# A softmax attention layer with PV grouped over two key steps, maxima over 128x1024, and the turn of the maxima on VectorE

### What is the reference?

```python
q, k, v = proj(Wq, bq), proj(Wk, bk), proj(Wv, bv)      # (B, 16, 1024, 16)
q, k = _apply_rope(q, sin2, cos2), _apply_rope(k, sin2, cos2)
attn = jnp.einsum('bhqd,bhkd->bhqk', q, k) * scale
attn = jax.nn.softmax(attn, axis=-1)
out = jnp.einsum('bhqk,bhkd->bhqd', attn, v)
x = _layernorm(x + out @ Wo + bo)
gu = jnp.einsum('bsd,hd->bsh', x, ternary_quant(w_gate_up))
h = jax.nn.silu(gate) * up
x = _layernorm(x + jnp.einsum('bsh,dh->bsd', rms_norm(h), ternary_quant(w_proj)))
```

### What does the change do?

PV is issued in every second step for the two steps behind it, eight matmuls together, and reads from a ring of 16 probability tiles. The ring's second half lies over buffers of the prologue. The maxima are taken by one VectorE reduction over two PSUM banks (128x1024), which also negates, and two such tiles alternate where three tiles of one bank did. In an even step the two wide tiles are filled behind the first and the second L519; in an odd step behind the first and the third. The maxima are turned by a VectorE block transpose (32x32 blocks), and four DMAs in place of one put them under the q stack; the transpose on TensorE and the copy on ScalarE are gone. The ternary magnitudes stand at other places of VectorE's list. The lines that are left out move tiles to other banks and count semaphores anew.

```diff
 TILES = 2 * 2 * ST
-MAG_AT = (3, 5, 7, 9)
-INVERT_AT = (3, 8, 13)
+MAG_AT = (2, 4, 5, 6)
+INVERT_AT = (2, 4, 6)
...
-        early = sb("early", [P, NCH * KT * CH + 2 * S], F32)
+        part01 = early[:, NCH * KT * CH + 2 * S:].bitcast(BF16)
...
+        ring = [*(probs[:, n, :] for n in range(8)),
+                *(early[:, NCH * KT * CH + n * CH:NCH * KT * CH + (n + 1) * CH] for n in range(8))]
...
+        nmT = sb("nmT", [P, 2, 32], BF16)
+        negm32 = sb("negm", [P, 2, 32], BF16)
+        negm = negm32[:, :, 0:MROWS * ST].rearrange("p h (r t) -> p h r t", r=MROWS)
...
-        scoresT = [bank(n) for n in range(5)]
-        scores = [bank(3 + n) for n in range(3)]
-        pv = bank(6)
-        turn = bank(7).bitcast(BF16)[0:MROWS * ST, 0:P]
-        projected = [bank(0), bank(1), bank(2), bank(6)]
+        scoresT = [bank(n) for n in (0, 1, 2, 4, 5)]
+        scores = [psum[:, 4:6, :], psum[:, 6:8, :]]
+        pv = bank(3)
+        projected = [bank(n) for n in range(4)]
...
             if isinstance(i, int) and i == 0:
-                return range(5 * s - FIRST_STEP, min(5 * s + 5 - FIRST_STEP, TILES))
+                return range(2 * (5 * s // 2) - FIRST_STEP, 2 * (5 * (s + 1) // 2) - FIRST_STEP)
...
         def pv_place(i, s):
 
 
-            if isinstance(i, int) and i >= PAIRS - 1:
-                return 2 if i < PAIRS else 3
-            return 2 if s % HALF == 1 else 1
-
-        def turn_slot(i, h):
-
-
-            if isinstance(i, int) and i == 0:
-                return (6, 2)[h]
-            return (5, 1)[h]
+            if s % 2:
+                return None
+            return 3 if isinstance(i, int) and i == PAIRS else 2
+
+        def max_place(s, w):
+
+            return w if s % 2 == 0 or w == 2 else 2 * w
...
-                after(rows_copied, n + 1)
-                sp.dma_start(qst[KROWS:KROWS + MROWS, k, h, :], nmT[:, h]).then_inc(mrow[h], 16)
+                after(negmT, n + 1)
+                for g in range(4):
+                    dst = qst[KROWS:KROWS + MROWS, k, h, :].rearrange("r (t g q) -> r t g q", g=4, q=32)[:, :, g, :]
+                    sp.dma_start(dst, nmT[32 * g:32 * g + MROWS * ST, h]).then_inc(mrow[h], 16)
...
-                ge(pe, sc_used, TILES * i + (TILES + m - tile_before(m) + 1))
-                pe.matmul(scores[turn_of(m)], qst[0:KROWS, kk, h, t * P:(t + 1) * P],
-                          kst[0:KROWS, kk, h, half * CH:(half + 1) * CH], start=True, stop=True).then_inc(sc_ready, 1)
-
-            def turn_negm(n, h):
-
-                pe.wait_ge(negm_ready, n + 1)
-                ge(pe, rows_copied, n)
-                pe.transpose(turn, negm[:, h].rearrange("p r t -> p (r t)"), eyeb[:]).then_inc(negmT, 1)
+                if half == 0:
+                    ge(pe, sc_used, 2 * ST * i + (2 * ST + w - 1))
+                mm = pe.matmul(scores[w % 2][:, half, :], qst[0:KROWS, kk, h, t * P:(t + 1) * P],
+                               kst[0:KROWS, kk, h, half * CH:(half + 1) * CH], start=True, stop=True)
+                if half == 1:
+                    mm.then_inc(sc_ready, 1)
...
             def values(i, k, s):
 
-                there = heads(i, s)
-                pe.wait_ge(exp_done, tile_count(i, 4 * s + 2 * there[-1][0] + 1))
-                if s == 0 and exists(i):
+                pe.wait_ge(exp_done, tile_count(i, 4 * s + 2 * heads(i, s)[-1][0] + 1))
+                if s == 1 and exists(i):
                     pe.wait_ge(vst_ready, i + 1)
-                if s % HALF == 0 and exists(i):
+                if s % HALF == 1 and exists(i):
                     ge(pe, o_ready, 2 * i - 1 + s // HALF)
-                for h, d, key in there:
-                    for c in range(2):
-                        g = 2 * h + c
-                        mm = pe.matmul(pv[32 * g:32 * g + 32, :], vst[:, (k + d) % 2, key, h, :],
-                                       probs[:, (4 * s + g) % 8, :], start=(key == 0), stop=(key == ST - 1))
+                for ss in (s - 1, s):
+                    for h, d, key in heads(i, ss):
+                        for c in range(2):
+                            g = 2 * h + c
+                            mm = pe.matmul(pv[32 * g:32 * g + 32, :], vst[:, (k + d) % 2, key, h, :],
+                                           ring[(4 * ss + g) % 16], start=(key == 0), stop=(key == ST - 1))
                 mm.then_inc(pv_done, 1)
...
-                        for m in due[len(due) * g // 4:len(due) * (g + 1) // 4]:
-                            max_scores(i, k, m, at)
+                        for w in range(len(due) // 2):
+                            if max_place(s, w) == g:
+                                max_scores(i, k, due[2 * w], at)
+                                max_scores(i, k, due[2 * w + 1], at)
                         if g == pv_place(i, s):
                             if s > 0:
                                 values(i, k, s - 1)
                             elif exists(i - 1):
                                 values(i - 1, (k - 1) % BUFS, ST - 1)
-                    if s == turn_slot(i, 1) and exists(i):
-                        turn_negm(2 * i + 1, 1)
-                    if s == turn_slot(i, 0) and exists(i + 1):
-                        turn_negm(2 * i + 2, 0)
...
-            def copy_rows(i, h):
-
-                act.wait_ge(negmT, 2 * i + (h + 1))
-                ge(act, mrow[h], 16 * i)
-                act.activation(nmT[:, h], turn, ACT.Copy).then_inc(rows_copied, 1)
...
-                    ge(act, pv_done, ST * i + (s - 1))
+                    ge(act, pv_done, HALF * i + (s // 2 - 1))
+                    if isinstance(i, int) and i == 0 and s == 2:
+                        for m in range(2):
+                            act.wait_ge(stored[m], 64)
                     for m in [4 * s + 2 * h + c for h, _, _ in heads(i, s) for c in range(2)]:
                         act.wait_ge(scT_ready, tile_count(i, m))
-                        act.activation(probs[:, m % 8, :], scoresT[bank_of(i, m)], ACT.Exp, scale=SCALE
+                        act.activation(ring[m % 16], scoresT[bank_of(i, m)], ACT.Exp, scale=SCALE
                                        ).then_inc(exp_done, 1)
...
             def reduce(n, h, first, last):
 
+                if first == 0:
+                    ge(dve, negm_ready, n - 1)
                 for c in range(first, last):
-                    m = c + h * (TILES // 2)
-                    dve.wait_ge(sc_ready, 2 * ST * n + (c + 1))
-                    dve.tensor_reduce(mx[:, h, c // 2, c % 2:c % 2 + 1], scores[turn_of(m)], AX_X, ALU.max
-                                      ).then_inc(sc_used, 1)
+                    dve.wait_ge(sc_ready, ST * n + (c + 1))
+                    dve.tensor_reduce(nm[:, h, c:c + 1], scores[c % 2], AX_XY, ALU.max, negate=True).then_inc(sc_used, 1)
-            def negate_max(n, h):
-                dve.wait_ge(sc_used, 2 * ST * n + 2 * ST)
-                ge(dve, negm_ready, n - 1)
-                dve.tensor_reduce(nm[:, h, :], mx[:, h], AX_X, ALU.max, negate=True).then_inc(nm_ready, 1)
+            def turn_negm(i, h):
+
+                dve.wait_ge(negm_ready, 2 * i + (h + 1))
+                ge(dve, mrow[h], 64 * i)
+                dve.transpose(nmT[:, h], negm32[:, h]).then_inc(negmT, 1)
...
-            reduce(0, 0, 0, 3)
+            reduce(0, 0, 0, 2)
             less_high(PROJ - 1)
-            reduce(0, 0, 3, 2 * ST)
-            negate_max(0, 0)
-            reduce(1, 1, 0, 2 * ST)
+            reduce(0, 0, 2, ST)
+            reduce(1, 1, 0, 2)
+            turn_negm(0, 0)
+            reduce(1, 1, 2, ST)
...
-                    for c in range(2 * ST):
+                    for c in range(ST):
                         reduce(2 * i + 2, 0, c, c + 1)
                         if c == 1:
-                            negate_max(2 * i + 1, 1)
+                            turn_negm(i, 1)
                         if ternary and c in MAG_AT:
                             magnitudes(i - 1, MAG_AT.index(c))
                         if isinstance(i, int) and i == LOOP_STEPS + 1 and c in INVERT_AT:
                             invert_sums(INVERT_AT.index(c))
                     reduce(2 * i + 3, 1, 0, 2)
-                    negate_max(2 * i + 2, 0)
-                    reduce(2 * i + 3, 1, 2, 2 * ST)
+                    turn_negm(i + 1, 0)
+                    reduce(2 * i + 3, 1, 2, ST)
                 elif exists(i):
-                    negate_max(2 * i + 1, 1)
+                    turn_negm(i, 1)
...
             def split_max(n, h):
 
-                after(nm_ready, n + 1)
+                after(sc_used, ST * n + ST)
                 after(negmT, n - 1)
```

More of the change, by code:

```diff
@@ L29 @@
 ACT = mybir.ActivationFunctionType
+AX_XY = mybir.AxisListType.XY
 AX_X = mybir.AxisListType.X
@@ L87, in ge @@
                 eng.wait_ge(s, value)
-        early = sb("early", [P, NCH * KT * CH + 2 * S], F32)
```

(64 more changed lines are left out.)

### Where does the old version spend its time?

The page is one execution under the profiler, slowest core; times in us unless marked ns, Lnnn a source line. Parts: engine busy times, 40 slices in busy tenths (PEclk is TensorE's granted clock), DMA queues, the critical chain, the costliest instruction groups (busy, mean ns, idle before and its releaser), DMA issues.

```text
span 585.7 us, 12061 instructions
## 1 busy us (share of the span) xinstructions
PE 552.1 (94%) x3141; PEld 218.8 (37%) x3156; DVE 482.2 (82%) x865; ACT 419.6 (72%) x726; POOL 219.8 (38%) x405
## 2 busy tenths in 40 slices
PE   8875999999999899999899999999999889999984
PEld 3333522222222222222222232232233256666654
DVE  4997999898988789889798898898853288888865
ACT  6434656878878588787787888878778567777672
POOL 1986601254343333334324343331351133333322
PEclk9996999999999899999999999999999999999999
DMA  8969614302302023021130220202200010000001
GB/s 285 343 148 234 142 20 148 62 7 60 65 8 61 6 59 63 7 59 42 24 64 6 59 58 12 59 7 67 64 6 6 11 39 18 19 18 18 20 18 37
DMA packets 25641, 35.86 MB, mean 61 GB/s; under 512 B 5504, under 2 KB 19200, under 8 KB 25600
## 3 DMA queue, kind: packets, MB, share of 16 engines
q1 hardware_dynamic: 25600, 35.41, 24.2%
HBM read 24.45 MB, written 8.52 MB: 56 GB/s over the span
## 4 chain that ended last, share of the span: by engine, by line
PE 84%; DVE 9%; issue 3%; ACT 2%; POOL 1%; DVEq 0%; POOLq 0%; ACTq 0%
PE psum L533 22%; PE psum L519 21%; PE psum L504 19%; PE psum L592 8%; PE psum L621 5%; PE psum L580 2%; DVE mx L834 2%; PE psum L490 2%; PE psum L609 2%; DVE resid L815 2%; PE psum L480 2%; DVE resid L822 1%; DVE probs L822 1%; PE psum L511 1%; DVE probs L815 1%
## 5 line engine op out<-in xcount | busy, mean ns | idle before, releaser
L834 DVE TENSOR_REDUCE mx<-psum 128x1 f32<-128x512 f32 x512 | 322.1, 683 | 45.9 <-PE psum L504 40.7
L768 ACT ACTIVATE probs<-psum 128x512 f32<-128x512 f32 x512 | 275.1, 598 | 83.4 <-PE psum L519 81.9
L504 PE MATMUL psum<-stage 96*128 96x512 bf16 x512 | 193.7, 385 | 10.8 <-DVE mx L834 7.4
L519 PE MATMUL psum<-stage 99*128 99x512 bf16 x512 | 193.5, 384 | 1.6 <-ACT probs L768 1.6
L533 PE MATMUL psum<-probs,vst 128*32 128x512 f32 x1024 | 140.8, 605 | 0.0
L519 PEld LDWEIGHTS psum<-stage 99*128 99x128 bf16 x512 | 49.5, 98 | 147.9 <-ACT probs L768 95.1
L504 PEld LDWEIGHTS psum<-stage 96*128 96x128 bf16 x512 | 49.8, 98 | 75.4 <-DVE mx L834 43.4
L592 PE MATMUL psum<-wT,stage 128*128 128x512 bf16 x241 | 55.1, 379 | 2.3 <-ACT osb L728 0.8
L1055 POOL TENSOR_TENSOR tq<-tsign 128x512 bf16<-128x512 bf16 x12 | 13.9, 1157 | 71.1 <-ACT tsign L778 71.1
L1018 POOL CAST negm<-nm 128x8 bf16<-128x8 f32 x32 | 6.1, 191 | 85.3 <-DVE nm L850 85.3
L533 PEld LDWEIGHTS psum<-probs,vst 128*32 128x32 f32 x1024 | 20.7, 108 | 46.1 <-issue 24.4
(11 more groups left out here) (85 smaller groups left out, 571.8 us busy)
## 6 DMA issues: line engine op xcount, KB each, us to landing
stage<-qk_parts SPq DMA_DIRECT2D x32, 192.0 KB, 3.7
stage<-qk_parts SPq DMA_DIRECT2D x32, 128.0 KB, 4.0
qk_parts<-part SPq DMA_DIRECT2D x8, 384.0 KB, 4.9
qk_parts<-wT SPq DMA_DIRECT2D x8, 384.0 KB, 4.7
early<-x_t SPq DMA_DIRECT2D x4, 512.0 KB, 7.6
attn<-w_gu SPq DMA_DIRECT2D x1, 2048.0 KB, 13.6
stage<-qk_parts SPq DMA_DIRECT2D x32, 64.0 KB, 4.1
resid<-x SPq DMA_DIRECT2D x2, 1024.0 KB, 7.1
```

The lines of the kernel that those rows point to most:

```text
L504: pe.matmul(scores[turn_of(m)], qst[0:KROWS, kk, h, t * P:(t + 1) * P], kst[0:KROWS, kk, h, half * CH:(half + 1) * CH], start=True, stop=T ...
L519: pe.matmul(scoresT[bank_of(i, m)], kst[0:KROWS + MROWS, kk, h, key * P:(key + 1) * P], qst[0:KROWS + MROWS, kk, h, c * CH:(c + 1) * CH], ...
L768: act.activation(probs[:, m % 8, :], scoresT[bank_of(i, m)], ACT.Exp, scale=SCALE).then_inc(exp_done, 1)
L834: dve.tensor_reduce(mx[:, h, c // 2, c % 2:c % 2 + 1], scores[turn_of(m)], AX_X, ALU.max).then_inc(sc_used, 1)
```

### How long did it take before?

| what | value |
|---|---|
| median of 3 runs (584.8 to 590.23) | 584.95 us |
| span of the profiled execution | 585.7 us |
| busy over the span: PE, DVE, ACT, POOL | 94%, 82%, 72%, 38% |
| window 90 to 412 us (key steps of the pairs): PE, DVE, ACT, POOL busy | 318.47, 283.15, 257.53, 115.32 us |
| PE idle in that window until a maximum was taken | 3.5 us, 2 times |
| DVE idle in that window until L504 had its tile | 34.0 us, 93 times |
| granted TensorE clock in that window | 0.99 |
| key steps in that window (868 PV records, 8 to a step) | 108.5, so 2.97 us each |
| POOL, mean: gscale steps (x4), tdiff (x2), split steps (x4) | 239, 1043, about 196 ns |

### Faster or slower?

Slower: a run takes 7.9% more time than it did.

The changed kernel takes 632.16 us (median of 4 runs, 630.93 to 632.62) against 584.91 us before: ratio 1.0788, 95% interval 1.0755 to 1.0821. It is slower, and the time lies above the forecast range.

A forecast was written before the change was run, and what follows sets the result against it. The prediction took TensorE's order to set the time, with savings there outweighed by waits for wide maxima and GpSimd: some 14 us in twelve pairs, 4 in pair 0, 2 in the last, prologue gaining 2; 603, taken as 601 us (581 to 614).

The forecast's parts named there:

- forecast range: Whole kernel: 601 us predicted, 80% range 581 to 614; slower by over 1% had chance 0.70.
- TensorE's order sets the time: Key steps: eight narrow-matmul slots and a PV block make 2.85 us, 5.7 us for two steps, 5.94 us on average.
- the idle time behind the long block: Key steps, behind the grouped PV block: VectorE idles after TensorE's 0.6 us stand; no size of its own given.
- the switch saved: TensorE, two key steps: one of two switches to float32 and back goes, about 0.25 us.
- two undisturbed steps: Key steps without waits: 16 slots (3.5 us) and one block of about 1.85 us with its 0.09, 5.45 us.
- two wide tiles make TensorE stand 0.6 us: Two key steps: TensorE waits 0.6 us for the second wide maximum, so two steps become about 6.05 us.
- the other side of my forecast: If the second tile's wait vanishes: two steps 5.45 us, kernel near 562 us; faster by over 1% had chance 0.15.
- VectorE's turn waits 0.5 us per pair for GpSimd: Each pair: after the late last magnitude GpSimd needs about 5 us; VectorE's turn waits in order, another 0.5 us.
- the magnitudes only lengthen VectorE's own wait: Each pair: two of four magnitudes (0.28 us each) stand between the first two maxima and lengthen TensorE's wait for the second.
- The pairs at the ends: Outside the twelve middle pairs: pair 0 loses about 4 us, the last pair about 2, the prologue gains 2.
- The sum: About 1.2 us more per pair in twelve pairs, some 14 us; with the ends 585 + 18 = 603 us, taken as 601.

### Why was the prediction wrong?

**The main cause.** PV grouped over two key steps, alone on the kernel before, took 620.97 us against 585.25 us: 36 of the 47 us of the change. TensorE is one producer for two consumers, VectorE (maxima) and ScalarE (exp), and each has a ring of three PSUM banks in that kernel. A block of two PV steps is 1.86 us without a new tile for either. Both run dry behind it, 0.70 and 1.01 us on VectorE and 1.76 and 1.42 us on ScalarE at two blocks in a row. Afterwards TensorE can't give the time back: it runs ahead, fills a ring, and stands until a bank is free. VectorE's eight maxima at 0.60 us are 4.8 us and ScalarE's eight exps with a copy or sign about 4.5 us, against 3.5 us of narrow matmuls between two blocks. Two steps, 5.83 us before, became 6.28 us.

How long TensorE stands can be read from its starts, since narrow matmuls that nothing holds up start 0.22 us apart. This is what the distances hold beyond that, added up over one pair (of the pairs 1 to 12, without a loop boundary), in us:

| kernel | a pair | ahead of matmuls for exp | ahead of matmuls for maxima |
|---|---|---|---|
| before | 23.33 | 0.00 | 0.02 |
| PV grouped alone | 25.14 | 1.79 | 0.91 |
| the same, maxima over half of the keys | 24.16 | 1.79 | 0.00 |
| the same, exps over half of the columns too | 22.50 | 0.13 | 0.03 |
| the whole change | 26.27 | 2.57 | 1.76 |
| the whole change, turns two maxima later | 25.59 | 2.57 | 1.07 |
| the same, maxima narrow | 25.14 | 2.61 | 0.44 |

Grouping PV takes four times 0.24 us from a pair (0.15 us of block and one gap of 0.09 us in two steps) and adds 2.70 us of standing: 23.33 - 0.96 + 2.70 = 25.07 us, and 25.14 was measured. The proof is that TensorE's work can stay and the standing go: with maxima and exps over half of their columns the same grouped kernel took 575.81 us, and 600.12 us with the maxima alone halved. In every kernel with the long block, as long as the exps are whole, TensorE stands longer for ScalarE than for VectorE. What was not tried is a deeper ring by itself, so it is argued, not shown, that more banks would have helped.

The Trainium skill, Perfetto Trace Analysis, section "Optimization Strategy", says that a gap which repeats on the engine that should be saturated can mean that there is too little SBUF or PSUM for the next tile. The trace agrees as far as the repeated gaps go: TensorE stands for a bank several times in every pair, 2.70 us in all with PV grouped alone.

**That TensorE's order sets the time, so that its savings count.** This was the step that failed, and with it the idle time behind the long block, which I named for VectorE, gave no time in the sum, and left out for ScalarE. That TensorE's order sets the time is true of the kernel before: TensorE waited for a maximum 3.5 us in 322 us. But VectorE was busy in 88% and ScalarE in 80% of that window, and the order of one short PV block per step kept all three going. I counted the switch saved (0.25 us per two steps) and gave 5.45 us for two undisturbed steps. The saving is real, since a pair took 22.50 us instead of 23.33 when both consumers were relieved. With whole maxima and exps the standing took it back: 2.70 us per pair with PV grouped alone, 4.33 us in the whole change, of which 2.57 us were for ScalarE, where my sum had nothing.

**That two wide tiles make TensorE stand 0.6 us.** The wait is there, but it is smaller, and I took it for the sole cause. Two double steps without ternary work took 6.10 us each, where I had forecast 6.05; that is luck, for of the 1.3 us that TensorE stood in the two, 0.7 us were ahead of matmuls for exp. Over a pair of the whole change it stood 1.76 us for maxima, where I had 2.4, and 0.69 us of these came from the early place of the turns. With narrow maxima in the same four banks and the late transposes the kernel took 621.23 us against 624.66 us with wide ones, a pair 25.14 us against 25.59. Wide tiles cost 0.45 us per pair, and without them the block still costs TensorE 3.05 us of standing per pair. For the same reason the other side of my forecast, 562 us if only the tile's wait vanished, was no real way out. The Trainium skill, Perfetto Trace Analysis, section "Optimizing Scalar/DVE Operations", says that breaking up instructions may let work be done sooner where ScalarE or VectorE isn't saturated but causes bubbles on other engines; these two runs agree, with 3.4 us (VectorE was 74% busy in the changed kernel).

**That VectorE's turn waits 0.5 us per pair for GpSimd.** The mechanism was right and the size too small. I saw only the turn of one half, behind the late magnitudes (1.61 us idle). The other turn waits 2.10 us, because GpSimd's split stands in its list behind 4.5 us of ternary rounding, and so began 3.2 us after its last maximum was there; the rounding in its turn had waited 6.93 us for ScalarE's sign, and so for the late magnitudes. Moved two maxima later in VectorE's list, the turns gave back 7.5 us (632.16 to 624.66 us), 0.68 us per pair.

**That the magnitudes only lengthen VectorE's own wait.** They do more: summed late, they hold up GpSimd's differences, and ScalarE's sign of these waited 27.4 us in twelve pairs with the exps behind it. With the magnitudes moved behind the first four maxima as well, the kernel took 618.74 us, another 5.9 us less. In my sum the magnitudes had about 0.3 us per pair (what 1.2 us leave beside four times 0.11 us and the 0.5 us of the turn). These and the turns together were worth 13.4 us, though the magnitudes then stood one wide maximum earlier than in the kernel before, so not all of it is a cost of the change.

**The pairs at the ends.** Pair 0 lost 4.4 us by its end against 4 forecast less 2 gained in the prologue, and the last steps and pair 15 lost 3.7 against 2. Not forecast at all: pair 14 lost 5.4 us. The rows of maxima now go through four small DMAs, and there they landed so late that PE stood 2.30 us; from 455.9 us on the granted clock was 0.50 for 6.8 us, and the block took 3.64 us in place of 1.92. In pair 0 the same happened: PE stood 2.11 us for these DMAs, and the granted clock was 0.50 from 70.2 to 80.5 us, where the kernel before was at 1.00; that is a part of the 4.4 us. This is the timeline of PE at both places, in the changed kernel:

```profile
70.70 0.61 PE L516 MATMUL psum<-stage 99*128 99x512 bf16 x1 [2.11 <-DMA stage<-nmT]
...
456.55 0.61 PE L516 MATMUL psum<-stage 99*128 99x512 bf16 x1 [2.30 <-DMA stage<-nmT]
457.09 3.64 PE L530 MATMUL psum<-early,vst 128*32 128x512 f32 x16
```

With PV grouped alone, which keeps the single DMA, pair 14 took 23.95 us; every run with the VectorE transpose took 28.3 to 29.3 us there. The issue of the four took 3.06 us (447.66 to 450.72) where the single one took 0.80, and three DMAs of 512 KB each, issued from 440.34 on, still kept the DMA engines busy until about 454 us. Whether the number of DMAs or their neighbours in the queues made them late was not tried.

**The sum.** Of the difference of 45.1 us between the profiled executions, the twelve middle pairs hold 29.3 us where I had 14. I forecast 1.2 us more per pair; it is 2.94 us where no loop boundary lies (the kernel before lost 5.8 us at two boundaries, the changed one 0.4 us; that gain was not forecast, and it came with the wide tiles: with PV grouped alone it was 6.2 us, with narrow maxima in four banks 3.6, with wide ones less than 0.5). Of the 2.94, 1.81 us come with the grouping alone, 0.45 with the wide tiles, 0.68 with the early place of the turns. The turn on VectorE itself seems free: with narrow maxima a pair is 25.14 us both with the old turn and with the new one placed late, though the number of banks and the places of the maxima differ too. It took about 0.35 us per pair of work from TensorE, and TensorE stood 0.35 us longer. The parts were taken in one order only, and the shares are of that order.

### What carries over to other kernels?

Where one engine feeds two others through rings, a long block of other work on it leaves both dry once their rings are empty (here up to 1.76 us of a block of 1.86). Count, between two blocks, each consumer's work plus its dry time, not the producer's work alone. That a deeper ring would cover the block follows from this, but no run here shows it. Saving a producer's switches helps only while every consumer has the slack to catch up within the rest of the period: 80% and 88% busy was too much here. And when a step is moved to an engine with an in-order list, ask what stands ahead of its input on the engine that makes it, and put it as late as its deadline permits.

### What did the hardware show beyond what was expected?

- Eight PV matmuls (float32, four column groups, two key steps) hold TensorE for 1.85 us and four hold it for 1.00 us, so grouping saves 0.15 us of block time and one gap of 0.09 us per two steps.
- One reduction over 128x1024 in two PSUM banks takes 1216 ns, two over 128x512 take 683 ns each with starts 0.60 us apart; for the whole kernel 301.7 us of busy time against 322.1 us.
- After TensorE stood 2.30 us for a DMA, its granted clock was 0.50 for 6.8 us, and the PV block in that stretch took 3.64 us, near twice 1.92: the lower of the two levels, 1.2 GHz. After it stood 2.11 us in pair 0 the clock was 0.50 for 10.2 us, and in the kernel before, after 1.81 us at a loop boundary, for 3.4 us. Stops of up to 0.66 us in the middle pairs left the granted clock at 1.00 (window 110 to 400 us of the changed kernel).
- In the kernel of half maxima and half exps VectorE and ScalarE each stand about 2.0 us behind a block, and it is the fastest of all, with 0.16 us per pair in which TensorE stands: here the idle time of the consumers cost nothing.
